# Pairwise field products: one buffer of turned fields, and a ring of 407 pairs

**Profiler page.** How to read it: one execution, slowest core, us unless ns; L and a number is a source line. 1 busy time by engine, 2 the same in 40 slices (tenths; PEclk the granted TensorE clock), 3 DMA queues, 4 the chain that set the end, 5 groups by cost and what they waited for, 6 DMA issues and landing times.

```text
span 684.6 us, 8668 instructions
## 1 busy us (share of the span) xinstructions
PE 595.6 (87%) x2800; PEld 260.2 (38%) x2800; DVE 591.2 (86%) x880; ACT 41.1 (6%) x69; POOL 0.7 (0%) x6
## 2 busy tenths in 40 slices
PE   6969997979979799797989979799897988979991
PEld 3323342524334243343525424244342424434240
DVE  3959997979979799897989989799797989979992
ACT  2000000101001010000100001010010100001010
POOL 0000000000000000000000000000000000000000
PEclk9989999999999999998998999899999999999996
DMA  8999999999999999999999999999999999999996
GB/s 363 418 431 428 435 421 438 426 433 420 422 431 423 420 412 413 426 408 444 393 408 428 411 428 428 430 398 407 429 418 427 419 414 425 398 435 430 418 429 279
DMA packets 17429, 285.29 MB, mean 417 GB/s; under 512 B 1936, under 2 KB 1936, under 8 KB 2832
## 3 DMA queue, kind: packets, MB, share of 16 engines
q1 hardware_dynamic: 15264, 269.49, 93.1%
q10 hardware_dynamic: 2160, 15.73, 5.4%
HBM read 25.17 MB, written 260.05 MB: 417 GB/s over the span
## 4 chain that ended last, share of the span: by engine, by line
DMA 37%; DVE 30%; issue 20%; PE 9%; DVEq 1%; SPq 0%
DMA out<-staging 37%; DVE staging L263 26%; PE products L217 9%; DVE staging L265 4%; DMA x_sb<-x 1%; PE turned L186 1%; DVEq L250 0%; SPq L140 0%; DVEq L92 0%; DVEq L123 0%; DVEq L249 0%
## 5 line engine op out<-in xcount | busy, mean ns | idle before, releaser
L263 DVE TENSOR_TENSOR staging<-products,x_sb 128x768 f32<-128x768 f32 (+6 forms) x624 | 575.2, 972 | 79.7 <-DMA out<-staging 55.4
L217 PE MATMUL products<-w_sb,left 64*128 64x384 f32 (+5 forms) x2528 | 558.6, 552 | 68.0 <-DVE staging L263 58.6
L217 PEld LDWEIGHTS products<-w_sb,left 64*128 64x128 f32 x2528 | 230.0, 193 | 366.2 <-DVE staging L263 220.4
L159 ACT COPY left<-turned 128x512 f32<-128x512 f32 x68 | 39.8, 585 | 625.0 <-PE turned L186 625.0
L265 DVE TENSOR_TENSOR staging<-products,x_sb 128x64 f32<-128x64 f32 x256 | 54.6, 219 | 0.0
L186 PE MATMUL turned<-ident,x_sb 128*128 128x128 f32 x272 | 46.0, 296 | 5.8 <-DMA x_sb<-x 5.8
L186 PEld LDWEIGHTS turned<-ident,x_sb 128*128 128x128 f32 x272 | 30.1, 146 | 43.0 <-issue 42.6
L159 ACT ACT_TABLE_LOAD x1 | 1.3, 1283 | 0.8 <-PEq L294 0.8
L152 POOL TENSOR_SCALAR_AFFINE_SELECT ident<-ident 128x128 f32<-128x128 f32 x1 | 0.3, 292 | 0.1
L150 POOL MEMSET ident<- 128x128 f32 x1 | 0.2, 204 | 0.3 <-POOLq L294 0.3
L294 POOL MEMSET const-bfloat16-1.0<- 128x1 bf16 x1 | 0.1, 101 | 0.0
## 6 DMA issues: line engine op xcount, KB each, us to landing
out<-staging SPq DMA_DIRECT2D x16, 3520.0 KB, 16.6
out<-staging SPq DMA_DIRECT2D x16, 3008.0 KB, 12.6
out<-staging SPq DMA_DIRECT2D x16, 2784.0 KB, 14.9
out<-staging SPq DMA_DIRECT2D x16, 2496.0 KB, 13.0
out<-staging SPq DMA_DIRECT2D x16, 2112.0 KB, 15.7
out<-staging SPq DMA_DIRECT2D x16, 1952.0 KB, 15.9
x_sb<-x ACTq DMA_DIRECT2D x15, 1024.0 KB, 12.5
w_sb<-w SPq DMA_DIRECT2D x2, 1152.0 KB, 20.9
```

Source lines behind the costliest of these rows:

```text
L159: nc.scalar.copy(left[odd][:, b * BATCH:(b + 1) * BATCH, :].rearrange("p m b -> p (m b)"), turned[b % 2][:, :]).then_inc(left_set, 1)
L217: done = nc.tensor.matmul(products[slot][:, half, at * E:(at + size) * E], left[odd][rows, m, :], w_sb[rows, col:col + size * E], start=Tr ...
L263: done = nc.vector.tensor_tensor(dst, products[slot][:, :, at * E:(at + n) * E], right, ALU.mult)
```

**Old kernel.**

| what | value |
|---|---|
| median time | 686.43 us |
| profiled execution: its own time, its span | 686.73 us, 684.6 us |
| TensorE busy | 595.6 us (87%) |
| VectorE busy | 591.2 us (86%) |
| ScalarE busy | 41.1 us (6%) |
| HBM read and written | 25.17 MB and 260.05 MB |
| mean rate over the span | 417 GB/s |
| chain that ended last | DMA 37%, VectorE 30%, issue 20%, TensorE 9% |

**Computes.**

```python
PAIRS = np.array(list(itertools.combinations(range(32), 2)))
xi = x[:, PAIRS[:, 0]]
xj = x[:, PAIRS[:, 1]]
out = jnp.einsum('bpe,pfe->bpf', xi, W) * xj
```

**Patch.** TensorE's loop body now holds one tile instead of two, and `left` has one buffer instead of two. The fields land in `x_new`, from which TensorE turns them; ScalarE copies them to `x_sb`, which VectorE reads. The next load is issued when the fields of the tile before it are turned and copied. A batch of turned fields is copied to `left` once the last step that reads the old batch is done (`LAST_USE`: steps 15, 27, 35 and 38 of 0 to 38). The ring has 407 pairs instead of 343, with other places, and VectorE waits for places before single couples instead of before a store's first couple. Each tile is still sent as the same six stores.

```diff
-RING = 343
-PLACE = [[0, 61, 171, 265, 0, 87], [153, 214, 0, 94, 172, 259]]
-PLACE_FREE = [{0: [(2, False)], 1: [(3, False)], 2: [(4, False), (5, False)], 4: [(0, True), (1, True)]},
-              {0: [(2, False)], 1: [(3, False)], 2: [(4, False), (5, False)], 3: [(0, True)], 4: [(1, True)]}]
-FLIPS = {21: 0, 25: 1, 29: 2, 33: 3}
+RING = 407
+PLACE = [[0, 70, 187, 329, 0, 101], [171, 272, 0, 94, 182, 338]]
+PLACE_FREE = [{0: [(1, 2)], 1: [(1, 3)], 3: [(1, 4)], 5: [(1, 5)], 7: [(0, 0)], 9: [(0, 1)]},
+              {0: [(1, 2)], 2: [(1, 3)], 3: [(1, 4)], 5: [(1, 5)], 6: [(0, 0)], 10: [(0, 1)]}]
+FLIPS = {16: 0, 18: 1, 20: 2, 29: 3}
+LAST_USE = [max(k for k, s in enumerate(STEPS) for p in s if p[0] // BATCH == b) for b in range(BATCHES)]
...
+        x_new = sb("x_new", [P, N * E])
         x_sb = sb("x_sb", [P, ROUND, N * E])
-        left = [sb(f"left{k}", [P, M, P]) for k in range(2)]
+        left = sb("left", [P, M, P])
...
+            def load(t):
+                act.wait_ge(flipped, t * BATCHES)
+                act.wait_ge(x_set, t)
+                nc.scalar.dma_start(x_new[:, :], x_rows[bass.ds(t * P, P), :]).then_inc(x_in, 16)
+            def copy_x(t, odd):
+                act.wait_ge(x_in, 16 * (t + 1))
+                nc.scalar.copy(x_sb[:, odd, :], x_new[:, :]).then_inc(x_set, 1)
...
+            def tile(t, odd, next_x=True, more=True):
+                if next_x:
+                    act.wait_ge(drained, SLOTS + t * NSTEP)
+                    copy_x(t + 1, 1 - odd)
...
                 for b in range(BATCHES):
-                    copy_left(t + 1, 1 - odd, b)
+                    if more and b == 2:
+                        load(t + 2)
+                    act.wait_ge(multiplied, t * NSTEP + LAST_USE[b] + 1)
+                    copy_left(t + 1, b)
...
-            each_tile(pe, tile)
+            with pe.Fori(0, TILES) as t:
+                tile(t)
...
-                        if STORE_OF[m] > begun:
-                            begun = STORE_OF[m]
-                            for c, same in PLACE_FREE[odd].get(begun, ()):
-                                of = odd if same else 1 - odd
-                                tiles = turn + (1 if same else odd)
-                                dve.wait_ge(stored[of][c], 16 * (tiles + (of and c in CREDITS)))
+                        if a == 0:
+                            for back, c in PLACE_FREE[odd].get(m, ()):
+                                of = (odd - back) % 2
+                                tiles = turn + (odd - back) // 2 + 1
+                                dve.wait_ge(stored[of][c], 16 * (tiles + ((of, c) in CREDITS)))
```

More of the change, by code:

```diff
@@ L62 @@
 STORE_END = [max(k for k, s in enumerate(STEPS) for p in s if p[0] in couples) for couples in STORES]
-RING = 343
-PLACE = [[0, 61, 171, 265, 0, 87], [153, 214, 0, 94, 172, 259]]
-PLACE_FREE = [{0: [(2, False)], 1: [(3, False)], 2: [(4, False), (5, False)], 4: [(0, True), (1, True)]},
-              {0: [(2, False)], 1: [(3, False)], 2: [(4, False), (5, False)], 3: [(0, True)], 4: [(1, True)]}]
-CREDITS = [c for waits in PLACE_FREE[0].values() for c, same in waits if not same]
-FLIPS = {21: 0, 25: 1, 29: 2, 33: 3}
+RING = 407
+PLACE = [[0, 70, 187, 329, 0, 101], [171, 272, 0, 94, 182, 338]]
+PLACE_FREE = [{0: [(1, 2)], 1: [(1, 3)], 3: [(1, 4)], 5: [(1, 5)], 7: [(0, 0)], 9: [(0, 1)]},
+              {0: [(1, 2)], 2: [(1, 3)], 3: [(1, 4)], 5: [(1, 5)], 6: [(0, 0)], 10: [(0, 1)]}]
+CREDITS = {((odd - back) % 2, c) for odd in range(2) for waits in PLACE_FREE[odd].values() for back, c in waits
+           if back > odd}
+FLIPS = {16: 0, 18: 1, 20: 2, 29: 3}
+LAST_USE = [max(k for k, s in enumerate(STEPS) for p in s if p[0] // BATCH == b) for b in range(BATCHES)]
+assert LAST_USE[0] < 16
 def place(odd, i):
@@ L109, in fields_kernel @@
         w_in = [sem(f"w_in{c}") for c in range(len(W_CHUNKS))]
-        x_in = [sem(f"x_in{k}") for k in range(ROUND)]
+        x_in = sem("x_in")
+        x_set = sem("x_set")
         ones_set = sem("ones_set")
@@ L128, in _ @@
         def _(sp):
-            sp.dma_start(x_sb[:, 0, :], x_rows[0:P, :]).then_inc(x_in[0], 16)
+            sp.dma_start(x_new[:, :], x_rows[0:P, :]).then_inc(x_in, 16)
             for c, couples in enumerate(W_CHUNKS):
@@ L145, in _ @@
                 for c in range(len(STORES)):
-                    sp.wait_ge(stored[odd][c], 16 * (TILES // 2 + (odd and c in CREDITS)))
+                    sp.wait_ge(stored[odd][c], 16 * (TILES // 2 + ((odd, c) in CREDITS)))
         @block.gpsimd
@@ L156, in _, with copy_left, flip @@
         def _(act):
-            def copy_left(t, odd, b):
+            def load(t):
[5 more added lines that the diff above has]
+                nc.scalar.copy(x_sb[:, odd, :], x_new[:, :]).then_inc(x_set, 1)
+            def copy_left(t, b):
                 act.wait_ge(flipped, t * BATCHES + b + 1)
-                nc.scalar.copy(left[odd][:, b * BATCH:(b + 1) * BATCH, :].rearrange("p m b -> p (m b)"),
+                nc.scalar.copy(left[:, b * BATCH:(b + 1) * BATCH, :].rearrange("p m b -> p (m b)"),
                                turned[b % 2][:, :]).then_inc(left_set, 1)
+            copy_x(0, 0)
             for b in range(BATCHES):
[L163 to L168, removed]
-                else:
-                    act.wait_ge(drained, SLOTS + t * NSTEP)
-                    nc.scalar.dma_start(x_sb[:, 1 - odd, :], x_rows[bass.ds((t + 1) * P, P), :]
-                                        ).then_inc(x_in[1 - odd], 16)
+                copy_left(0, b)
+            load(1)
+            def tile(t, odd, next_x=True, more=True):
+                if next_x:
+                    act.wait_ge(drained, SLOTS + t * NSTEP)
+                    copy_x(t + 1, 1 - odd)
+                else:
+                    act.sem_inc(x_in, 16)
                 for b in range(BATCHES):
-                    copy_left(t + 1, 1 - odd, b)
-            each_tile(act, tile, ROUNDS - 1)
-            for k in range(ROUND):
-                tile(TILES - ROUND + k, ROUNDS - 1, k, k == ROUND - 1)
+                    if more and b == 2:
+                        load(t + 2)
+                    act.wait_ge(multiplied, t * NSTEP + LAST_USE[b] + 1)
+                    copy_left(t + 1, b)
+            each_tile(act, lambda t, turn, odd: tile(t, odd), ROUNDS - 1)
+            tile(TILES - 2, 0, more=False)
+            tile(TILES - 1, 1, next_x=False, more=False)
         @block.tensor
         def _(pe):
-            def flip(odd, b):
+            def flip(b):
                 for c in range(BATCH):
@@ L186, in flip @@
                     done = nc.tensor.transpose(turned[b % 2][:, c * P:(c + 1) * P],
-                                               x_sb[:, odd, 2 * m * E:(2 * m + 2) * E], ident[:])
+                                               x_new[:, 2 * m * E:(2 * m + 2) * E], ident[:])
                 done.then_inc(flipped, 1)
             pe.wait_ge(ident_set, 1)
-            pe.wait_ge(x_in[0], 16)
+            pe.wait_ge(x_in, 16)
             for b in range(BATCHES):
@@ L195, in _, with tile @@
                     pe.wait_ge(left_set, b - 1)
-                flip(0, b)
-            def tile(t, turn, odd):
+                flip(b)
+            def tile(t):
                 w_seen, batch_seen = -1, -1
@@ L204, in tile @@
                     last_m = pieces[-1][0]
-                    if odd == 0 and W_CHUNK_OF[last_m] > w_seen:
+                    if W_CHUNK_OF[last_m] > w_seen:
                         w_seen = W_CHUNK_OF[last_m]
@@ L217, in tile @@
                                 done = nc.tensor.matmul(products[slot][:, half, at * E:(at + size) * E],
-                                                        left[odd][rows, m, :], w_sb[rows, col:col + size * E],
+                                                        left[rows, m, :], w_sb[rows, col:col + size * E],
                                                         start=True, stop=True)
@@ L223, in tile @@
                         if FLIPS[k] == 0:
-                            pe.wait_ge(x_in[1 - odd], 16 * (turn + odd + 1))
+                            pe.wait_ge(x_in, 16 * (t + 2))
                         pe.wait_ge(left_set, (t + 1) * BATCHES + FLIPS[k] - 1)
-                        flip(1 - odd, FLIPS[k])
-            each_tile(pe, tile)
+                        flip(FLIPS[k])
+            with pe.Fori(0, TILES) as t:
+                tile(t)
         @block.vector
@@ L234, in _ @@
             dve.sem_inc(drained, SLOTS)
-            for c in CREDITS:
-                dve.sem_inc(stored[1][c], 16)
+            for of, c in sorted(CREDITS):
+                dve.sem_inc(stored[of][c], 16)
             def tile(t, turn, odd):
-                dve.wait_ge(x_in[odd], 16 * (turn + 1))
-                begun = -1
+                dve.wait_ge(x_set, t + 1)
                 for k, pieces in enumerate(STEPS):
```

**Forecast.** The prediction took transfers as the bound, with DMA engines full at 429 GB/s; two thirds of at most 10.3 us of starvation, about 7 us, would be won, giving 679.5 us, range 676.0 to 685.0.

**Outcome.** About level: a run takes 0.17% more time than it did.

The changed kernel takes 687.9 us (median of 21 runs, 686.8 to 688.37), the kernel before in the same runs 686.58 us (686.32 to 686.83). The ratio is 1.0017, with a 95% interval of 1.0011 to 1.0023: slower by 1.3 us, or 0.2%. The profiled execution took 688.12 us with a span of 685.1 us.

What follows compares the result with a forecast made beforehand.

Steps and rivals of the forecast that it cites:

- a ring that keeps the DMA engines fed: Store ring: more pairs queued when a wait ends, so much of the DMA engines' starvation goes; about 7 us won.
- The second dip named: Short stretches of the kernel before: the DMA share falls to 0.51, then "in the next round to 0.71".
- at least 214 pairs: New ring: at least 214 pairs queued whenever a wait ends, against 171 when the old plan's third store group starts.
- the sum: 200 to 600 us: returning from 417 and 419 to 429 GB/s saves 5.6 and 4.7 us, 10.3 us at most.
- the tail as unchanged: End of the kernel: head and tail, like the bytes moved, stay as they were.
- The 7 us: Forecast gain: two thirds of at most 10.3 us, since TensorE's clock will still fall at waits.
- The terms called hidden: Behind the transfers: ScalarE's added copy of the fields, first matmul under 1 us later, twice as many TensorE loop turns.
- The feared way to slower: Single buffer: TensorE waits for ScalarE's copies beyond 3.5 us spare a tile; 0.3 us over in 16 tiles gives 691 us.

**Why the prediction was wrong.**

The prediction was 679.5 us, 7 us less than before, by way of a ring that keeps the DMA engines fed; measured were 687.9 us, 1.3 us more.

**What came true.** The larger ring was to keep more work queued whenever VectorE's wait for a place ends, and so to fill the dips of the DMA share. In the changed kernel the dips are filled: the lowest 4 us between 300 and 480 us has a share of 0.86, where it was 0.51, VectorE ends 4.7 us earlier, and fifteen of the sixteen DMA engines finish the last store 3.0 us earlier (676.3 against 679.3 us). The ring is not the whole of it: the same stretch has a lowest share of 0.68 with the ring alone in the kernel before, and of 0.77 with the old ring in the changed kernel. Two readings of the prediction were off, but neither decided the outcome. The second dip named, 0.71 at 448 us, comes three tiles after the first, not one round of two tiles. And "at least 214 pairs" queued at the end of a wait holds for the waits that occurred in the changed kernel, but with the ring alone one occurred at whose end 172 pairs were queued.

**The step that failed** is the sum: that time in which the DMA engines lack work, by their mean share and rate, is time that can be won, so that 417 and 419 GB/s could go back towards 429. The mean of sixteen engines hid the one that sets the end. In both kernels one share of each store lands late. In the changed kernel it is that of the fifth engine in the order in which rows are dealt out (of tiny loads of one to fifteen rows behind the last store, those of five rows and more had one late count, those of four and fewer none); in the kernel before, which engine it is was not tested. The late share's time per tile, from the last count of a tile's first store to that of the next tile's, is 41.29 to 41.39 us before and 41.32 to 41.52 us after, from the third tile to the fifteenth. A tile moves 260.05 / 16 + 1.05 = 17.3 MB, and 17.3 MB in 41.33 us are 419 GB/s: the rate of 417 and 419 GB/s from 200 to 600 us, which was taken for starvation, is this engine's pace. The 429 GB/s from 80 to 200 us were reached while the other fifteen were still running ahead of it: the last count of a tile's first store came 0.2 us behind the fifteenth in the second tile, 2.5 us in the fifth and 4.0 us in the seventh. In the deepest dip of the kernel before, a DMA share of 0.51 from 324 to 328 us, the late engine was over 4 us behind and had work; and the wait of VectorE that led to the dip was itself one for a late count, 4.0 us after the fifteenth (317.4 against 313.3 us). The prediction also took the tail as unchanged, and it grew.

**Main cause of the measured outcome.** The 7 us were not won because a store has landed when its last share has, and the kernel ends with the late engine, whose load the change leaves as it was: the last count of the final store comes at 684.1 us before and at 684.6 us after. The larger ring only lets the others run further ahead: the tail in which one engine works alone grew from about 5 to 8 us. Shown by runs: the kernel before with the new ring and its waits alone took 686.56 us against 686.46 us (ratio 1.0004, 0.9994 to 1.0013), though fifteen engines ended 4.2 us earlier. In the changed kernel one more packet of 8 KB a tile for each of the first four engines left the time at 687.27 us, and the same for the first five made it 692.37 us. A limit that all engines share would have cost about as much with four as with five.

The Trainium skill (Perfetto Trace Analysis, What "DMA-bound" means) lists specific DMA engines among the things that can bind a DMA-bound kernel. The trace agrees, with 41.3 us a tile on one engine in dip and burst alike.

**The terms called hidden.** The prediction put the copy of the fields, the later start and the doubled turns of the loop behind the transfers. With the new ring that held to within the 1.3 us measured. With the old ring of 343 pairs put back into the changed kernel it did not: 694.12 us, 7.85 us over the kernel before. There the loads' packets took 46.2 us of each engine instead of 38.4 us, and the other engines ended as late as 685.7 us. So the ring does pay in the changed kernel, for a cost that the change itself brought. The longer load packets are the likeliest part of that cost, but no run moved the load alone, and the cause stays open.

**The feared way to slower,** TensorE kept waiting by the single buffer of turned fields, did not show: TensorE's three waits for ScalarE's copies in the trace after are 0.8 us at the longest, and VectorE ended at 666.2 us instead of 670.9 us.

**The 1.3 us.** The span grew by 0.5 us in the profiled runs (684.6 to 685.1). The rest lies outside the span: time less span was 2.1 us before and is 3.0 us in the profiled run after; of its 21 runs six have 2.0 to 2.2 us and fifteen 2.9 to 3.4 us. The ring alone in the kernel before has 1.7 to 2.1 us, and the old ring in the changed kernel 3.0 to 3.4 us, so it is not the ring's. No cause was found for it.

**What to carry to other kernels.**

A mean DMA share near 1 with dips does not say that the dips can be won; look at the end first, and where the share stands at about one sixteenth for some microseconds, one engine is late and sets the pace. Compare the last count on a store's semaphore with the fifteenth over the whole run: if the last one keeps an even step from tile to tile while the others vary, expect nothing from more buffering, as here. More work on that engine cost its full price (5.1 us for 4.9 us of packets); that less work on it pays was not shown. When a change has a part that wins and parts that cost, run the winning part alone in the old kernel, since parts need not add up: the ring was worth 6 us over the changed kernel with the old ring, and nothing in the kernel before.

**What the runs showed of the hardware.**

- One DMA engine's share of the stores was slower in every kernel of this study, and only beside the others. In the kernel before, a store of 110 pairs took that engine 8.60 us, from last count to last count in one tile, where the ninth count took 8.30 us; the final store, which it ended alone, took 5.02 us where the ninth count had taken 5.04 us. The Trainium skill (DMA: Bandwidth & Descriptors, Latency and other measured facts) calls engines 7 and 15 the ones that are usually slower; here, where SyncE and ScalarE issue all transfers, it is the fifth, in the changed kernel, where it was looked for. The reason is open.
- Loads of the same bytes cost unlike amounts: 38.4 us of each engine in the changed kernel, 46.2 us with the old ring. What makes the packets longer is open.
- Near the end of the kernel four transfers of four rows took SyncE 7.34 us to issue, and four more 12.17 us. A store of 112 rows took 0.35 us ahead of them and 1.99 us between them.
